# Layer 1's first steps in another order, key selection inside the first group, the expert plan by tile per partition

**Profile.** One profiled execution on the slowest core, in us unless ns is written; L12 is line 12 of the kernel. 1 busy time (PEld: TensorE's weight loads), 2 busy tenths in 40 slices (PEclk: granted clock), 3 DMA queues, 4 the chain that ended last, 5 costly groups with the idle time before them and its releaser, 6 DMA issues.

```text
span 1213.4 us, 29180 instructions
## 1 busy us (share of the span) xinstructions
PE 1031.1 (85%) x10030; PEld 693.5 (57%) x10030; DVE 804.4 (66%) x1978; ACT 606.3 (50%) x1758; POOL 440.2 (36%) x375
## 2 busy tenths in 40 slices
PE   1768999998788999987798999987779999985993
PEld 1444666666444767665455666755435776764652
DVE  7637576676667667676775667676785767676442
ACT  1532556555443555655533555655525565552552
POOL 3404622502334441503443351422355153230452
PEclk9888999998898999999898999999899999997997
DMA  8940000000000000000000000000030000000225
GB/s 133 231 186 9 2 2 2 2 2 19 12 1 10 1 2 2 2 2 21 11 1 10 2 2 2 2 8 15 10 104 11 2 2 2 2 19 14 73 69 165
DMA packets 44658, 35.43 MB, mean 29 GB/s; under 512 B 21857, under 2 KB 37417, under 8 KB 44481
## 3 DMA queue, kind: packets, MB, share of 16 engines
q1 hardware_dynamic: 37952, 26.97, 8.5%
q0 software_dynamic: 2272, 4.69, 1.2%
q10 hardware_dynamic: 4272, 1.70, 0.5%
HBM read 17.24 MB, written 16.45 MB: 28 GB/s over the span
## 4 chain that ended last, share of the span: by engine, by line
PE 59%; DVE 21%; issue 9%; SPq 5%; DMA 3%; ACT 1%; DVEq 1%; POOL 0%; ACTq 0%; POOLq 0%
PE bank L1412 45%; PE bank L1459 11%; DVE probT L823 3%; SPq L530 3%; DVE nmax L900 2%; DVE arena L1047 2%; SPq L534 2%; PE bank L1526 1%; DVE og L849 1%; PE bank L1520 1%; DMA results<-arena 1%; DVE x L851 1%; DMA arena<-results 1%; DVE nmax L897 1%; PE bank L1738 1%
## 5 line engine op out<-in xcount | busy, mean ns | idle before, releaser
L1274 ACT ACTIVATE prob<-bank,nmax 128x128 f32<-128x128 f32 (+3 forms) x512 | 263.3, 528 | 115.1 <-DVE nmax L900 73.2
L1412 PE MATMUL bank<-arena 32*128 32x384 f32 (+3 forms) x3328 | 268.6, 460 | 22.4 <-DVE arena L1047 22.4
L900 DVE TENSOR_REDUCE nmax<-bank 128x1 f32<-128x128 f32 (+2 forms) x384 | 171.9, 503 | 122.6 <-PE bank L1412 122.6
L1412 PEld LDWEIGHTS bank<-arena 32*128 32x128 f32 x3328 | 153.8, 192 | 107.1 <-issue 46.6
L1459 PE MATMUL bank<-cst,prob 128*128 128x128 f32 x1280 | 179.8, 283 | 29.2 <-ACT prob L1274 11.5
L1459 PEld LDWEIGHTS bank<-cst,prob 128*128 128x128 f32 x1280 | 147.9, 145 | 60.1 <-ACT prob L1274 35.7
L1230 ACT ACTIVATE probT<-bank 128x512 f32<-128x512 f32 x176 | 101.8, 599 | 154.6 <-PE bank L1459 154.6
L662 POOL TENSOR_TENSOR og<-og 128x512 f32<-128x512 f32 x16 | 20.2, 1262 | 370.7 <-DVE og L849 297.9
L823 DVE COPY probT<-bank 128x512 f32<-128x512 f32 x144 | 96.0, 683 | 23.1 <-PE bank L1459 23.1
L1412 PE MATMUL bank<-probT,arena 128*32 128x128 f32 x2560 | 88.7, 280 | 23.7 <-DVE probT L823 23.7
L1274 ACT ACTIVATION_READ_ACCUMULATOR prob<-bank,nmax 128x1 f32 x512 | 104.9, 205 | 0.0
(11 more groups left out here) (335 smaller groups left out, 1785.1 us busy)
## 6 DMA issues: line engine op xcount, KB each, us to landing
lists<-rows SPq DMA_DIRECT2D x17, 520.0 KB, 6.3
arena<-lists SPq DMA_DIRECT2D x39, 65.0 KB, 1.8
shared<-ext_dram SPq DMA_DIRECT2D x8, 256.0 KB, 10.6
arena<-results SPq DMA_DIRECT2D x8, 256.0 KB, 6.0
x_all<-x SPq DMA_DIRECT2D x5, 256.0 KB, 2.0
xs<-x_next ACTq DMA_DIRECT2D x4, 256.0 KB, 3.2
shared<-L_ffn_kernel_gating_EDF SPq DMA_DIRECT2D x8, 128.0 KB, 2.6
shared<-L_ffn_kernel_up_EDF SPq DMA_DIRECT2D x8, 128.0 KB, 2.6
```

What stands on the lines that cost most here:

```text
L900: ins = dve.tensor_reduce(nmax[:, r, k:k + 1], bank[r][:, c0:c0 + w], AX_X, ALU.max, negate=True)
L1274: ins = act.activation(prob[:, r, c0:c0 + w], bank[r][:, c0:c0 + w], ACT.Exp, bias=nmax[:, r, k:k + 1], accum_out=sums[:, g % 2, a, q, r:r ...
L1412: return pe.matmul(out, l, r, start=start, stop=stop, skip_group_check=True)
```

**Starting point.**

- time, median of 3 runs: 1215.24 us (1213.41 to 1216.95)
- profiled execution: its own time / span: 1215.16 us / 1213.4 us
- mean granted TensorE clock: 0.951 of full speed
- busy: PE 85%, DVE 66%, ACT 50%, POOL 36% of the span
- chain that ended last: PE 59%, DVE 21%, issue 9%, SP queue 5%, DMA 3%
- granted clock, slice from 364 to 394 us, in tenths: 8

**Reference program.**

```python
xn = _layernorm(x)
# attention: 16 heads, three branches mixed by a gate
nq = _rms(xn @ w_cq, g_qnorm); q = [nq @ w_dq_nope, _rope(nq @ w_dq_rope)]
gate = softmax((xn @ w_gate).mean(axis=1))
ckv = _rms(xn @ w_ckv, g_kvnorm)
k1 = [ckv @ w_dk_nope, _rope(xn @ w_krope) / 16]; v1 = ckv @ w_dv
scores = (xn @ w_imp)[..., 0]
idx = sort(top_k(scores, 32))                  # selected keys
sel = xn[idx]; ks = rope(sel @ w_selk); vs = sel @ w_selv
kw = rope(xn @ w_wink); vw = xn @ w_winv
out = g0 * attn(q, k1, v1, causal) + g1 * attn(q, ks, vs) + g2 * attn(q, kw, vw, causal)
# mixture of 8 experts, 2 per token
p = softmax(xn @ router); w, e = top_k(p, 2); w = softmax(w)
ffn = sum_k w_k * (silu(xn @ gating[e_k]) * (xn @ up[e_k])) @ down[e_k]
x = x + out @ w_proj + ffn
```

**Patch.** The queries, RMS values and first keys are made in another order; of the selection's four pairs of counts, three follow the turning of the first queries and the last, with the rest of the selection, stands in the first window, and its matmuls one window later. Two of the three groups of filler matmuls (keep_busy) are gone. Router steps and the next sequence's first steps lie in other windows, and the transpose XQ lies in the last window instead of behind it. The plan holds one tile per partition and is turned into a row by TensorE; the constants are made at set-up. There are 12 slots for loaded tiles, and half of the result loads are issued by ScalarE.

```diff
...
-SLOTS, OUTS = 8, 6
+SLOTS, OUTS = 12, 6
...
 EXTRA = {
-    "pe": {(0, 0): [("S", "SELT"), ("T0", "KQ"), ("T1", "KS")], (0, 3): [("T0", "VS")],
-           (3, 2): [("S", "POS")], (3, 3): [("PV", "XN")]},
-    "dve": {(0, 0): [("M1", "cSELT"), ("M3", "cKQ"), ("C0", "gate")], (0, 3): [("C0", "cVS")],
-            (1, 0): [("C0", "R5 F3")], (2, 0): [("C0", "R9 R10 F8 F11 F12")], (3, 0): [("C0", "R14 R15")], (3, 1): [("M3", "R17 R18 F13")],
-            (3, 2): [("M3", "cPOS F14 F15")], (3, 3): [("C0", "F16 F17")], (3, 4): [("C3", "F18 F19")]},
-    "act": {(0, 0): [("E3", "cKS")], (1, 1): [("C1", "pexp")], (2, 1): [("C1", "wexp")], (3, 0): [("E3", "rows0 rows1")],
-            (3, 3): [("C1", "cXN")]},
-    "pool": {(0, 0): [("", "ropeS")], (3, 2): [("", "lists")]},
+    "pe": {(0, 0): [("T1", "RANK")], (0, 1): [("T2", "SELT"), ("QA", "KQ"), ("KB", "KS")], (0, 3): [("T0", "VS")],
+           (3, 2): [("S", "POS")], (3, 3): [("PV", "XN")], (3, 4): [("T0", "XQ")]},
+    "dve": {(0, 0): [("M3", "select"), ("C0", "gate")], (0, 1): [("", "onehot"), ("M1", "cSELT"), ("M3", "cKQ")], (0, 3): [("C0", "cVS")],
+            (1, 0): [("C0", "R5 F3")], (1, 4): [("C3", "F8 F11 F12")], (2, 0): [("C0", "R9 R10")], (2, 4): [("C3", "R14 F13")],
+            (3, 0): [("C0", "R15 F14")], (3, 1): [("M3", "R17 R18")], (3, 2): [("M3", "cPOS F15")], (3, 3): [("C0", "F16 F17")],
+            (3, 4): [("C3", "F18"), ("M3", "F19")]},
+    "act": {(0, 1): [("E3", "cKS")], (1, 1): [("C1", "pexp")], (2, 1): [("C1", "wexp")], (1, 0): [("E3", "rows0")], (2, 0): [("E3", "rows1")],
+            (3, 3): [("C1", "cXN")], (3, 4): [("C0", "silu cXQ")]},
+    "pool": {(0, 2): [("", "ropeS")], (3, 2): [("", "lists")]},
 }
 START = {
-    "pe": "XNT KA KB KRA KRB KN3 V3 CT QA QB QN KN1 V1 RANK",
-    "dve": "cKA cKB cKRA ropeQ",
-    "act": "cXNT cKRB cKN3 cV3 cCT cQN cKN1 cV1",
+    "pe": "XNT KA KB KN3 CT QA QB QN KRA KRB V3 KN1 V1",
+    "dve": "cKA cKB ropeQ",
+    "act": "cXNT cKN3 cCT cQN cKRA cKRB cV3 cKN1 cV1",
     "pool": "ropeK ropeR",
 }
 END = {
-    "pe": "PV- XQ REP1 REP0 AV2-",
+    "pe": "PV- REP1 REP0 AV2-",
     "dve": "rec mREP1 mREP0 cAV2-",
-    "act": "cf cPV- cXQ",
+    "act": "cf cPV-",
     "pool": "mix",
 }
 BY_WINDOW = "S PV cPV".split() + [k + str(r) for k in "METC" for r in range(GH)]
...
+            def counts(tt, st):
+
+
+                st.link(dve.scalar_tensor_tensor(stmp[:, 0:(tt + 1) * P], srow[:, 0:(tt + 1) * P], scol[:, tt:tt + 1], earlier[:, tt, 0:(tt + 1) * P], ALU.is_equal,
+                                                 ALU.mult, accum_out=scnt[:, 0, tt:tt + 1]))
+                st.link(dve.tensor_scalar(stmp[:, :], srow[:, :], scol[:, tt:tt + 1], None, ALU.is_gt, ALU.add, accum_out=scnt[:, 1, tt:tt + 1]))
+
+            def select(st):
+
+                counts(TT - 1, st)
+                st.link(dve.tensor_tensor(scnt[:, 0, :], scnt[:, 0, :], scnt[:, 1, :], ALU.add))
+                st.link(dve.tensor_scalar(issel[:, :], scnt[:, 0, :], float(KEEP), None, ALU.is_lt))
+                st.link(dve.tensor_scalar(selbefore[:, 0:1], issel[:, 0:1], 0.0, None, ALU.mult))
+                for tt in range(1, TT):
+                    ins = dve.tensor_tensor(selbefore[:, tt:tt + 1], selbefore[:, tt - 1:tt], issel[:, tt - 1:tt], ALU.add)
+                    if tt < TT - 1:
+                        st.link(ins)
+                ins.then_inc(s["issel_ready"], 1)
...
-                copies(("cKA", 0), b, st, None)
-                copies(("cKB", 0), b, st, None)
-
-                dve.wait_ge(s["gl_ready"], b + 1)
-                st.link(dve.tensor_reduce(gtmp[:, 0:1], bank[3][:, 0:3], AX_X, ALU.max))
-                dve.tensor_scalar(gtmp[:, 1:4], bank[3][:, 0:3], gtmp[:, 0:1], None, ALU.subtract).then_inc(s["gmax_ready"], 1)
-                copies(("cKRA", 0), b, st, None)
...
+                copies(("cKA", 0), b, st, None)
+                copies(("cKB", 0), b, st, None)
+                dve.wait_ge(s["gl_ready"], b + 1)
+                st.link(dve.tensor_reduce(gtmp[:, 0:1], bank[3][:, 0:3], AX_X, ALU.max))
+                dve.tensor_scalar(gtmp[:, 1:4], bank[3][:, 0:3], gtmp[:, 0:1], None, ALU.subtract).then_inc(s["gmax_ready"], 1)
                 for tt in range(TT):
                     ins = dve.tensor_copy(lg[:, tt, :], cat(tt)[:, P:])
                 ins.then_inc(s["pre_done"], 1)
 
+                turn_first_queries(b, st)
                 dve.wait_ge(s["srow_copied"], b + 1)
                 st.link(dve.tensor_tensor(stmp[:, :].rearrange("p (t n) -> p t n", t=TT), srow[:, :].rearrange("p (t n) -> p t n", t=TT),
                                           bc(ident.rearrange("p (a n) -> p a n", a=1), [P, TT, P]), ALU.mult))
                 st.link(dve.tensor_reduce(scol[:, :], stmp[:, :].rearrange("p (t n) -> p t n", t=TT), AX_X, ALU.add))
-
-                for tt in range(TT):
-                    st.link(dve.scalar_tensor_tensor(stmp[:, 0:(tt + 1) * P], srow[:, 0:(tt + 1) * P], scol[:, tt:tt + 1], earlier[:, tt, 0:(tt + 1) * P], ALU.is_equal,
-                                                     ALU.mult, accum_out=scnt[:, 0, tt:tt + 1]))
-                    ins = dve.tensor_scalar(stmp[:, :], srow[:, :], scol[:, tt:tt + 1], None, ALU.is_gt, ALU.add,
-                                            accum_out=scnt[:, 1, tt:tt + 1])
-                    st.link(ins)
-                st.link(dve.tensor_tensor(scnt[:, 0, :], scnt[:, 0, :], scnt[:, 1, :], ALU.add))
-                st.link(dve.tensor_scalar(issel[:, :], scnt[:, 0, :], float(KEEP), None, ALU.is_lt))
-
-                st.link(dve.tensor_scalar(selbefore[:, 0:1], issel[:, 0:1], 0.0, None, ALU.mult))
-                for tt in range(1, TT):
-                    ins = dve.tensor_tensor(selbefore[:, tt:tt + 1], selbefore[:, tt - 1:tt], issel[:, tt - 1:tt], ALU.add)
-                    if tt < TT - 1:
-                        st.link(ins)
-                ins.then_inc(s["issel_ready"], 1)
-
-                turn_first_queries(b, st)
+                for tt in range(TT - 1):
+                    counts(tt, st)
...
-            dve.tensor_scalar(full, iota[:, 0:TOKENS // P], float(P), None, ALU.mult)
-            dve.tensor_copy(at[:, 0:KEEP], iota)
-            dve.tensor_scalar(at[:, KEEP:], iota[:, 0:TILES + 1 - KEEP], float(KEEP), None, ALU.add)
             pl.link(dve.tensor_copy(count[:, :], bank[0][:, 0:E]))
-            per = pairs[:, 0:TOKENS // P, :].rearrange("p a b -> p (a b)").rearrange("p (e k) -> p e k", e=E)
-            pl.link(dve.tensor_tensor(per, to(count[:, :], TOKENS // P), by(full, E), ALU.is_gt))
-            pl.link(dve.tensor_reduce(tiles_of[:, :], per, AX_X, ALU.add))
-            pl.link(dve.tensor_tensor(pairs[:, 0:E, :], by(tiles_of[:, :], E), before8, ALU.mult))
-            pl.link(dve.tensor_reduce(first_of[:, :], pairs[:, 0:E, :], AX_X, ALU.add))
+            pl.link(dve.tensor_tensor(per[:, :, :], to(count[:, :], TOKENS // P), by(full[:, :], E), ALU.is_gt))
+            pl.link(dve.tensor_reduce(tiles_of[:, :], per[:, :, :], AX_X, ALU.add))
+            pl.link(dve.tensor_tensor(pairs[:, :, :], by(tiles_of[:, :], E), before8, ALU.mult))
+            pl.link(dve.tensor_reduce(first_of[:, :], pairs[:, :, :], AX_X, ALU.add))
+            dve.tensor_scalar(mine[:, :], first_of[:, :], lane_f[:, :], None, ALU.is_le)
             pl.link(dve.tensor_tensor(upto[:, :], first_of[:, :], tiles_of[:, :], ALU.add))
-            pl.link(dve.tensor_tensor(pairs[:, :, :], to(at, E), by(upto[:, :], TILES + 1), ALU.is_ge))
-            pl.link(dve.tensor_reduce(tile_expert[:, :], pairs[:, :, :], AX_X, ALU.add))
-            pl.link(dve.tensor_tensor(pairs[:, :, :], pairs[:, :, :], by(tiles_of[:, :], TILES + 1), ALU.mult))
-            pl.link(dve.tensor_reduce(tile_first[:, :], pairs[:, :, :], AX_X, ALU.add))
-            pl.link(dve.tensor_tensor(tile_first[:, :], at, tile_first[:, :], ALU.subtract))
-            dve.tensor_scalar(plan[:, 1, :], tile_expert[:, :], float(E - 1), None, ALU.min)
-            pl.link(dve.tensor_scalar(tile_first[:, :], tile_first[:, :], float(P), None, ALU.mult))
-            dve.scalar_tensor_tensor(plan[:, 0, :], tile_expert[:, :], float(TOKENS), tile_first[:, :], ALU.mult, ALU.add).then_inc(s["plan_ready"], 1)
-
-
-            dve.tensor_copy(lane_f[:, :], lane[:, :])
-            pl.link(dve.tensor_tensor(others[:, :, :], to(at, E), by(first_of[:, :], TILES + 1), ALU.is_ge))
-            pl.link(dve.tensor_tensor(pairs[:, :, :], to(at, E), by(upto[:, :], TILES + 1), ALU.is_ge))
-            pl.link(dve.tensor_tensor(others[:, :, :], others[:, :, :], pairs[:, :, :], ALU.subtract))
-            pl.link(dve.tensor_tensor(others[:, :, :], others[:, :, :], by(count[:, :], TILES + 1), ALU.mult))
-            pl.link(dve.tensor_reduce(rows_left[:, :], others[:, :, :], AX_X, ALU.add))
-            pl.link(dve.tensor_tensor(rows_left[:, :], rows_left[:, :], tile_first[:, :], ALU.subtract))
```

(126 more changed lines are left out.)

**Estimate beforehand.** GpSimd's key turning was to bound layer 1's start, TensorE elsewhere. Per sequence 7 us less 1.5 plus 3 gave 8.5 us, times four 34, plus 6 at the end: 40 us, so 1175 us, between 1156 and 1196.

**Effect.** Change in run time: +0.75%.

The changed kernel takes 1224.78 us (median of 4 runs, 1223.51 to 1225.53) where the kernel before, run beside it, takes 1215.8 us (median of 4 runs, of which the table above has the first three): ratio 1.0075, interval 1.0057 to 1.0093. It is slower by three quarters of a per cent, and lies outside the forecast range. The profiled execution took 1225.02 us with a span of 1223.3 us and a mean granted TensorE clock of 0.923 (before: 1213.4 us and 0.951).

A forecast was written before the change was run, and what follows sets the result against it.

The forecast's parts named there:

- router steps spread to idle places, the early transpose XQ and the early Silu table: Router and next-sequence steps moved to places taken as idle: a gain of 3 us per sequence, over four sequences.
- The early Silu: Silu table loaded early, ahead of the next layer 0: counted within a gain of 3 us per sequence, not sized alone.
- The selection inside the first window: Layer 1's last count pair and small selection steps, about 2.5 us, enter the first window: 1.5 us per sequence lost.
- The start: Layer 1's first steps, a serial VectorE chain run once per sequence: scores were to start 7 us earlier each time.
- The small operation on the RMS values: Line 736 in layer 1's start, 1.14 us beside GpSimd against 0.18 us earlier: some 2.5 us expected back there.
- the bound that it named: In layer 1's start, GpSimd's six key-turning operations of 1.27 us, 7.6 us, which the scores need, become the new bound.
- The end: Projection tail of 1.93 us, set-up constants, wide plan operations, twelve slots and split result loads: 6 us gained in all.
- The strongest way to the other side: Without fillers TensorE's clock falls to 1.2 GHz in the first windows, late keys and selection spread: 1222 us; slower, chance 0.04.

**Why the prediction was wrong.**

The forecast was 1175 us; the kernel took 1224.78 us, slower than the 1215.8 us before. Below, window g.u is the window u of scores in the group g of heads, both counted from 0, and a start runs from the beginning of the kernel, or from the last window of the sequence before, to the first exponential of window 0.0.

The main cause is the new place of small VectorE steps inside the groups. The forecast put them among 3 us per sequence to be gained: "router steps spread to idle places, the early transpose XQ and the early Silu table". It showed no row of these places, and they were not idle. In window 1.4 eleven operations of four columns stand between two copies of probabilities, and TensorE waits 2.76 us there instead of 0.49 us; in three of four sequences its clock then falls to 1.2 GHz for a while, and the window takes 13.7 us instead of 9.76 us. In window 2.4 other steps stand in the same place, with a wait of 2.53 us. Over all sequences the windows 1.4 to 3.3 took 18.8 us more. With these steps back in their old windows (and two row copies of ScalarE with them) the kernel took 1201.6 us, 0.990 of the kernel before: that alone turns the change from a loss into a gain. VectorE is busy in only 65% of the span, but a gap in it is room only where nobody waits for what stands behind the gap.

The early Silu, in the same term of the sum, was work added. The activation table is loaded (1.28 us) at the end of a sequence and again at the start of the next pass of the loop, and the first load delays the copies of the coefficients. Without it the kernel took 1214.4 us, 9 us less by the ratios. With both edits it took 1192.0 us, 0.982 of the kernel before.

The selection inside the first window was mis-sized: 1.5 us per sequence were taken for it, and windows 0.0 and 0.1 grew by 28.5 us over four sequences, or 7.1 us each. The forecast put 2.5 us of VectorE's time into the window, and that came out at 2.8 us; what it left out is who waits behind it. TensorE's next scores stood behind the selection's ranks (a wait of 2.55 us), they then ran at the lower clock (4.66 us instead of 2.88 us, with the granted clock of window 0.0 at 0.59 to 0.71 instead of 1.00), and the matmuls and copies that use the ranks lengthen window 0.1 from 9.35 to 12.27 us. With the ranks' matmuls behind the second scores the two windows gave back 9.4 us. It was still right to keep the selection there: with it moved wholly ahead of the scores, but behind the turned queries, the kernel took 1238.2 us, since TensorE then waited 9.18 us.

The start came out in size, 32.4 us where 7 us per sequence, 28 us in all, were forecast, with the loss to the early Silu in it; its steps did so only in part. The small operation on the RMS values that had taken 1.14 us beside GpSimd took 0.18 us, as said. But with the selection put back ahead of the scores the starts were 9.1 us longer than before the change, of which the early Silu explains 7.6 us, so the gain is the selection that left, and the RMS chain's own share of it isn't shown. The forecast also began its sum at 375.69 us, as the time of the first scores; in that trace other matmuls began there, and the scores at 378.34 us. And the bound that it named, the keys turned on GpSimd, was not the one that ended last: the keys were ready at 369.48 us, the scores began at 372.32 us behind TensorE's own matmuls, and the first maxima stood on VectorE behind three pairs of counts until 375.80 us. With two filler matmuls in the start the scores began 1.9 us earlier, and the kernel took 1224.9 us, the same as without them. That the sum of the start came close is in part luck.

The end was right in size: 6 us were taken, and from the last sequence's window 3.4 to the end it took 5.0 us less. The plan and the projection tail gave 1.2 us of it, the tile loop and the loads behind it the larger part; how much each of these changes is worth was not tried.

In sum, 40 us of gain were forecast and the span grew by 9.9 us, a miss of 49.9 us: 30.8 us where 12 us were expected from the term with the steps and 18.8 us were lost, 22.5 us at the selection (28.5 us instead of 6 us), 1.0 us at the end, less the 4.4 us that the starts gained beyond the forecast.

The strongest way to the other side had 1222 us, close to the measured time. It had the clock fall for want of filler matmuls, with the late keys and the selection spread over several windows. The clock of the first window did fall, and the selection did cost time there; but two fillers put back brought no time, and the clock of that window was 1.00 again as soon as the selection stood ahead of the scores. The loss that turned the sign, the steps in windows 1.4 and 2.4, is not in it. The mean clock fell from 0.951 to 0.923; what cost time were new waits inside the groups, and the clock added to some of them, 1.68 us in window 1.4.

**What to carry to other kernels.**

Before a step is put into a gap of a half-idle engine, look at what that engine does next and who waits for it: here eleven steps, 0.2 us apart, between two copies that feed one group of matmuls cost their full time, 2.27 us, and in three of four sequences the clock as well. When something long is moved off a serial start, ask which queue it enters and what stands behind it there: here the selection left the start and came back between the first and second scores. A change of many parts is best judged by splitting both traces at the same events: split at the first exponentials of the windows, this one shows a gain of 37 us and a loss of 47 us where the total shows only 10.

**What the runs showed of the hardware that was not expected.**

The same wait of TensorE in window 1.4 costs 2.27 us in one sequence, with the granted clock at 1.00, and 3.95 us in another, with 0.88; over the runs which sequence is hit changes. Window 3.1 took 8.46 us at a granted clock of 1.00 and 10.02 us at 0.83, in different sequences of one and the same execution of the kernel before. A mean clock is no price: the kernel before ran at 0.946 to 0.954 and took 1213.2 us, and beside it the changed kernel with the steps in their old windows and without the early Silu ran at 0.939 to 0.948 and took 1192.0 us.

An activation table loaded at the end of a loop's body was loaded again at its start, 1.28 us each.

Two VectorE operations of 0.69 us took 1.51 and 1.75 us beside GpSimd's, so work that is moved away from one such overlap can meet the next one.
